# The last 128 rows finished in two column halves, and the edge gathers moved to their loop heads

### Which function is being tuned?

```python
q = (x[sub] @ Wq.T + bq).reshape(-1, 8, 64)
k = (x[obj] @ Wk.T + bk).reshape(-1, 8, 64)
att = ((q * k).sum(-1) / 8).T
scores = zeros((8, n, n)).at[:, sub, obj].set(att)
scores = where(adj == 0, -inf, scores).at[:, di, di].set(1e-07)
factor = softmax(scores, axis=2).sum(axis=0) / 8
out = layernorm(x + factor @ x)
```

### Which lines change?

BY_BANK is 2, the value that was passed before. In the last bank of the last group, chunks 0 to 5 are summed in the bank as before and that sum is closed there. VectorE mixes it into x_row. The last two chunks are multiplied as columns 0 to 255 into ps_cnt and then as columns 256 to 511 into ps_a, and each half is mixed onto x_row by itself, with its own bn_stats. One bn_aggr over both halves gives mean and variance, in place of five small instructions. The shift is gone: the halves are normalised by subtracting the mean and multiplying by rstd, one instruction for each half. Each half is stored by itself, the first by SyncE and the second by ScalarE. On GpSimd the gathers for a tile of edges are issued at the head of the loop that uses them, and no longer at the end of the pass before.

```diff
+BY_BANK = 2
...
+        half_banks = (ps_cnt[:, 0:H // 2], ps_a[:, 1, 0:H // 2])
+        last_halves = (slice(0, H // 2), slice(H // 2, H))
...
             sp.wait_ge(last_made, 1)
-            sp.dma_start(out_rows[GR - 1, :, KB - 1:KB], y_row[:, KB - 1:KB]).then_inc(out_sent, 16)
-
-            sp.wait_ge(out_sent, 16 * (GR - 1 + len(LAST_BANKS)))
+            sp.dma_start(out_rows[GR - 1, :, KB - 1, last_halves[0]], y_row[:, KB - 1, last_halves[0]]).then_inc(out_sent, 16)
+
+            sp.wait_ge(out_sent, 16 * (GR + len(LAST_BANKS)))
...
-            pool.wait_ge(exp_in, 1)
-            nc.gpsimd.tensor_copy(ends[:], edge_sb[:, 0])
-            nc.gpsimd.tensor_copy(g_ends[:], table_row[:, 0:1])
-            pool.drain()
-            gather(x_src, x, 0).then_inc(own_in, 16)
-            gather(x_obj, x, 1).then_inc(obj_in, 16)
-
-            pool.wait_ge(g_sent, 16 * (GR - 1))
-            gather(g_src, g_table, 0, g_ends).then_inc(g_src_in, 16)
+            pool.sem_inc(pair_room, 1)
+            pool.wait_ge(rows_placed, 1)
             with pool.Fori(0, tiles) as a:
+                nc.gpsimd.tensor_copy(ends[:], edge_sb[:, bass.ds(a, 1)].rearrange("p o c -> p (o c)"))
+                nc.gpsimd.tensor_copy(g_ends[:], table_row[:, bass.ds(a, 1)])
                 nc.gpsimd.tensor_copy(late_index[:], late_slot[:, bass.ds(a, 1)])
                 nc.gpsimd.tensor_copy(row_index[:], out_slot[:, bass.ds(a, 1)])
                 pool.drain()
+                gather(x_src, x, 0).then_inc(own_in, 16)
                 with pool.Fori(0, tiles) as b:
-                    n = a * tiles + b
-
-                    pool.wait_ge(pair_room, n + 1)
-                    pool.wait_ge(obj_in, 16 * (n + a) + 16)
-                    nc.gpsimd.tensor_copy(obj_ends[:], edge_sb[:, bass.ds(b + 1, 1)].rearrange("p o c -> p (o c)"))
+
+                    pool.wait_ge(pair_room, a * tiles + b + 1)
+                    nc.gpsimd.tensor_copy(obj_ends[:], edge_sb[:, bass.ds(b, 1)].rearrange("p o c -> p (o c)"))
                     pool.drain()
                     gather(x_obj, x, 1, obj_ends).then_inc(obj_in, 16)
+
+                pool.wait_ge(g_sent, 16 * (GR - 1))
+                gather(g_src, g_table, 0, g_ends).then_inc(g_src_in, 16)
 
                 pool.wait_ge(parts_done, a + 1)
                 pool.sem_inc(late_ready, 1)
@@ -467,16 +467,6 @@
 
                 pool.wait_ge(late_sent, 16 * a + 16)
                 pool.wait_ge(fix_sent, 16 * a + 16)
-                pool.wait_ge(obj_in, 16 * (a * tiles + a + tiles) + 16)
-                nc.gpsimd.tensor_copy(g_ends[:], table_row[:, bass.ds(a + 1, 1)])
-                nc.gpsimd.tensor_copy(obj_ends[:], edge_sb[:, 0])
-                next_ends(a)
-                gather(x_src, x, 0).then_inc(own_in, 16)
-                gather(x_obj, x, 1, obj_ends).then_inc(obj_in, 16)
-                gather(g_src, g_table, 0, g_ends).then_inc(g_src_in, 16)
-
-                pool.wait_ge(own_in, 16 * a + 32)
-                pool.wait_ge(g_src_in, 16 * a + 32)
...
+        def mix_last_part(dve):
+
+            k = KB - 1
+            dve.wait_ge(sel_used, (CH - 1) * (GR - 1) + CH - BY_BANK)
+            dve.wait_ge(late_in[k], 16)
+            nc.vector.scalar_tensor_tensor(x_row[:, k, 0:H], ps_g[k][:], x_row[:, k, H:H + 1], x_row[:, k, 0:H],
+                                           ALU.mult, ALU.add).then_inc(last_part_mixed, 1)
+
+        def mix_last_half(dve, i):
+
+            g, k, half = GR - 1, KB - 1, last_halves[i]
+            dve.wait_ge(half_done, i + 1)
+            dve.wait_ge(last_part_mixed, 1)
+            nc.vector.scalar_tensor_tensor(y_row[:, k, half], half_banks[i], x_row[:, k, H:H + 1], x_row[:, k, half],
+                                           ALU.mult, ALU.add).then_inc(y_made, 1)
+            dve.wait_ge(y_made, KB * g + k + i + 1)
+            nc.vector.bn_stats(half_stats[:, i], y_row[:, k, half]).then_inc(stats_made, 1)
...
-            nc.vector.tensor_scalar(out_slot[:], out_slot_f[:], NONE, None, ALU.add)
+            nc.vector.tensor_scalar(out_slot[:], out_slot_f[:], NONE, None, ALU.add).then_inc(rows_placed, 1)
...
-                    dve.wait_ge(obj_in, 16 * (n + a) + 16)
+                    dve.wait_ge(obj_in, 16 * n + 16)
...
             g, last = GR - 1, KB - 1
-            for i, (k0, k1) in enumerate(LAST_BANKS):
+            for i, (k0, k1) in enumerate(LAST_BANKS[:-1]):
                 mix_last_rows(dve, k0, k1)
                 join_stats(dve, g, k0, k1, g + i)
+                if k1 == last:
+                    mix_last_part(dve)
                 scale_rows(dve, g, k0, k1, g + i)
-            dve.wait_ge(shift_made, g + len(LAST_BANKS))
-            nc.vector.tensor_scalar(y_row[:, last], y_row[:, last], rstd[:, last:KB], shift[:, last:KB], ALU.mult,
-                                    ALU.add).then_inc(last_made, 1)
+            for i in range(2):
+                mix_last_half(dve, i)
+            dve.wait_ge(stats_made, KB * GR + 1)
+            nc.vector.bn_aggr(mean_var[:], half_stats[:].rearrange("p s f -> p (s f)")).then_inc(mv_made, 1)
+            dve.wait_ge(std_made, g + len(LAST_BANKS))
+            nc.vector.reciprocal(rstd[:, last:KB], std[:, last:KB]).then_inc(rstd_made, 1)
+            dve.wait_ge(rstd_made, g + len(LAST_BANKS))
+            for half in last_halves:
+                nc.vector.tensor_scalar(y_row[:, last, half], y_row[:, last, half], mean_var[:, 0:1], rstd[:, last:KB],
+                                        ALU.subtract, ALU.mult).then_inc(last_made, 1)
...
-            for i, (k0, k1) in enumerate(LAST_BANKS):
+            for i, (k0, k1) in enumerate(LAST_BANKS[:-1]):
                 deviations(act, k0, k1, GR - 1 + i)
-                if k1 < KB:
-                    finish_rows(act, GR - 1, k0, k1, GR - 1 + i)
-                    send_rows(act, GR - 1, k0, k1)
+                finish_rows(act, GR - 1, k0, k1, GR - 1 + i)
+                send_rows(act, GR - 1, k0, k1)
+            act.wait_ge(mv_made, GR - 1 + len(LAST_BANKS))
+            nc.scalar.activation(std[:, KB - 1:KB], mean_var[:, 1:2], ACT.Sqrt, bias=eps_col[:], scale=1.0).then_inc(std_made, 1)
+            act.wait_ge(last_made, 2)
+            act.dma_start(out_rows[GR - 1, :, KB - 1, last_halves[1]], y_row[:, KB - 1, last_halves[1]]).then_inc(out_sent, 16)
...
+                            end = NT - TC * by_bank if k == KB - 1 else NT
                             nc.tensor.matmul(ps_g[k][:], w, x_hi[:, n], start=(n == 0), stop=False)
-                            last = nc.tensor.matmul(ps_g[k][:], w, x_lo[:, n], start=False, stop=(n == NT - 1))
+                            last = nc.tensor.matmul(ps_g[k][:], w, x_lo[:, n], start=False, stop=(n == end - 1))
                         if c == CH - 1:
                             last.then_inc(bank_done, 1)
                         if (c, k) in between_banks:
@@ -1323,7 +1344,7 @@
                         between[c]()
                 if by_bank:
                     pe.wait_ge(sel_made, selected(slot(g, CH - 1)))
-                    for k in range(KB):
+                    for k in range(KB - 1):
                         for c in range(CH - by_bank, CH):
                             for t in range(TC):
                                 w = sel[:, c % SEL_BUFS, t, k * P:(k + 1) * P]
@@ -1331,6 +1352,14 @@
                                 nc.tensor.matmul(ps_g[k][:], w, x_hi[:, n], start=False, stop=False)
                                 last = nc.tensor.matmul(ps_g[k][:], w, x_lo[:, n], start=False, stop=(n == NT - 1))
                         last.then_inc(bank_done, 1)
+                    for bank, half in zip(half_banks, last_halves):
+                        for c in range(CH - by_bank, CH):
+                            for t in range(TC):
+                                w = sel[:, c % SEL_BUFS, t, (KB - 1) * P:KB * P]
+                                n = TC * c + t
+                                nc.tensor.matmul(bank, w, x_hi[:, n, half], start=(n == NT - TC * by_bank), stop=False)
+                                last = nc.tensor.matmul(bank, w, x_lo[:, n, half], start=False, stop=(n == NT - 1))
+                        last.then_inc(half_done, 1)
```

More of the change, by code:

```diff
@@ L101, in build @@
         shift = sb("shift", [P, KB], F32)
+        mean_var = sb("mean_var", [P, 2], F32)
+        half_stats = sb("half_stats", [P, 2, 6], F32)
         eps_col = sb("eps_col", [P, 1], F32)
@@ L281, in build @@
         exp_in = sem("exp_in")
+        rows_placed = sem("rows_placed")
         exp_made = sem("exp_made")
@@ L287, in build @@
         last_made = sem("last_made")
+        last_part_mixed = sem("last_part_mixed")
+        half_done = sem("half_done")
         late_ready = sem("late_ready")
@@ L416, in gather @@
                     in_offset=bass.IndirectOffsetOnAxis(ap=ends[:, end:end + 1], axis=0))
-            def next_ends(a):
```

(4 more changed lines are left out.)

### What does the profiler show before the change?

The page is one execution under the profiler, slowest core; times in us unless marked ns, Lnnn a source line. Parts: engine busy times, 40 slices in busy tenths (PEclk is TensorE's granted clock), DMA queues, the critical chain, the costliest instruction groups (busy, mean ns, idle before and its releaser), DMA issues.

```text
span 468.7 us, 6098 instructions
## 1 busy us (share of the span) xinstructions
PE 460.1 (98%) x2155; PEld 210.8 (45%) x2155; DVE 302.0 (64%) x577; ACT 244.3 (52%) x390; POOL 133.4 (28%) x114
## 2 busy tenths in 40 slices
PE   8999999999999999999999999999999999999994
PEld 3444444444444444444444444444454444444442
DVE  6999999952948725975385037731569570795565
ACT  2453777724695933853665216940428580665402
POOL 1003888887888886001000000000002000010022
PEclk9999999999999999999999999999999999999998
DMA  8979999573494974777389506950507691662434
GB/s 290 345 247 415 355 354 343 184 254 98 134 380 139 368 283 139 272 267 259 145 296 397 249 21 268 371 238 0 176 11 246 252 377 62 235 248 78 90 115 157
DMA packets 32720, 107.33 MB, mean 229 GB/s; under 512 B 4850, under 2 KB 4975, under 8 KB 24754
## 3 DMA queue, kind: packets, MB, share of 16 engines
q1 hardware_dynamic: 20338, 86.87, 50.2%
q10 hardware_dynamic: 8912, 17.57, 10.5%
q0 software_dynamic: 3440, 2.51, 3.4%
HBM read 90.05 MB, written 17.30 MB: 229 GB/s over the span
## 4 chain that ended last, share of the span: by engine, by line
PE 94%; DMA 2%; DVE 1%; SPq 1%; ACT 1%; issue 0%; DVEq 0%
PE ps_g L1314 34%; PE ps_g L1315 34%; PE ps_g L1235 9%; PE ps_a L1235 4%; PE ps_b L1235 2%; PE ps_cnt L1235 2%; DMA x_space<-x 2%; PE ps_a L1366 2%; PE ps_g L1332 1%; PE ps_g L1331 1%; SPq L347 1%; PE ps_g L1288 1%; PE ps_g L1287 1%; ACT x_hi L1093 1%; DVE row_max L624 0%; PE ps_a L1352 0%
## 5 line engine op out<-in xcount | busy, mean ns | idle before, releaser
L1315 PE MATMUL ps_g<-x_lo,sel 128*128 128x512 f16 x736 | 278.9, 379 | 0.0
L1314 PE MATMUL ps_g<-x_hi,sel 128*128 128x512 f16 x736 | 278.9, 379 | 0.0
L1114 ACT ACTIVATE sel<-ind,down 128x512 bf16<-128x512 bf16 x246 | 155.4, 709 | 102.0 <-DVE ind L585 69.7
L406 POOL DMA_INDIRECT adj_val_space<-adj_t,adj_index_space x80 | 118.7, 1484 | 63.4 <-DVE adj_index_space L651 39.3
L1314 PEld LDWEIGHTS ps_g<-x_hi,sel 128*128 128x128 bf16 x736 | 72.1, 98 | 85.7 <-issue 0.5
L1315 PEld LDWEIGHTS ps_g<-x_lo,sel 128*128 128x128 bf16 x736 | 72.0, 98 | 85.9 <-issue 0.7
L585 DVE TENSOR_SCALAR ind<-adj_raw 128x2048 bf16<-128x2048 f32 x62 | 77.3, 1248 | 13.3 <-ACT sel L1114 6.6
L602 DVE TENSOR_TENSOR count<-count,ind 128x2048 bf16<-128x2048 bf16 x50 | 61.2, 1225 | 1.6
L1093 ACT ACTIVATE x_hi<-x_space,up 128x512 f16<-128x512 f32 x32 | 20.8, 712 | 38.4 <-DVE up L635 38.4
L521 DVE SCALAR_TENSOR_TENSOR y_row<-g_row,w_off,x_row 128x512 f32<-128x512 f32 x28 | 20.7, 740 | 29.8 <-ACT x_row L1162 21.8
L433 POOL COPY ends<-edge_sb 128x2 int32<-128x2 int32 x1 | 0.2, 182 | 134.5 <-DVE row_top L816 134.5
(11 more groups left out here) (266 smaller groups left out, 337.1 us busy)
## 6 DMA issues: line engine op xcount, KB each, us to landing
adj_raw<-adj_t SPq DMA_DIRECT2D x62, 1024.0 KB, 6.6
x_row<-x SPq DMA_DIRECT2D x8, 1024.0 KB, 5.4
x_space<-x SPq DMA_DIRECT2D x7, 1024.0 KB, 14.1
g_table<-g_row ACTq DMA_DIRECT2D x7, 1024.0 KB
out<-y_row ACTq DMA_DIRECT2D x7, 1024.0 KB, 9.1
adj_raw<-adj_t SPq DMA_DIRECT2D x8, 256.0 KB, 5.1
adj_val_space<-adj_t,adj_index_space POOLq DMA_INDIRECT x80, 5.2
row_table<-x_row ACTq DMA_DIRECT2D x1, 1026.0 KB, 7.7
```

The source lines that it names most:

```text
L406: pool.indirect_dma_start(out=adj_val[:, c:c + 1], out_offset=None, in_=adj_flat, in_offset=bass.IndirectOffsetOnAxis(ap=adj_index[:, c:c ...
L1114: nc.scalar.activation(sel[:, s % SEL_BUFS, t], ind[:, s % IND_BUFS, t], ACT.Copy, scale=down[:, n:n + 1]).then_inc(sel_made, 1)
L1314: nc.tensor.matmul(ps_g[k][:], w, x_hi[:, n], start=(n == 0), stop=False)
L1315: last = nc.tensor.matmul(ps_g[k][:], w, x_lo[:, n], start=False, stop=(n == NT - 1))
```

### What were the times without the change?

| | |
|---|---|
| median of 3 runs | 471.2 us |
| the profiled execution, its own time | 470.42 us |
| its span | 468.7 us |
| PE busy | 460.1 us, 98% of the span |
| DVE busy | 302.0 us, 64% |
| ACT busy | 244.3 us, 52% |
| PE in the chain that ended last | 94% |
| gathers by L414 in the last 12 us, issued at | 457.81, 459.11 and 460.39 us |

### What did the forecast say?

TensorE was taken to bound the kernel until its last product, with a serial tail of about 6 us behind it. Aggregation 0.45, shift 0.2 and store 0.3, less 0.05 for scaling, with rounding made -0.75: 470.4 us, range 469.6 to 471.3.

### What happened to the run time?

Change in run time: -0.20%.

| | before | after |
|---|---|---|
| median of 13 runs | 471.2 us (470.62 to 471.91) | 470.15 us (469.44 to 470.78) |
| ratio | 1 | 0.9980, 95% interval 0.9973 to 0.9987 |
| the profiled execution, its own time | 470.42 us | 470.78 us |
| its span | 468.68 us | 469.03 us |
| VectorE starts mixing the third bank | 459.31 us | 460.46 us |

The change made the kernel 1.05 us faster. The profiled execution of after happened to be one of its longer ones, so the two spans can't be subtracted. It reached the third bank 1.15 us later than the one of before. From there on the two can be laid side by side, and the tail is 0.80 us shorter.

A forecast was written before the change was run, and what follows sets the result against it.

The forecast's parts named there:

- the column halves: Last bank's two halves: VectorE, not TensorE, sets the pace; they end about 464.4 us, near 464.23 before, nothing won.
- one aggregation in place of five small VectorE operations: Between the last statistics and the deviation: saves about 0.45 us of the 0.70.
- no shift: Between the deviation and the scaling: dropping the shift saves 0.2 us of the 0.42.
- the mixing ahead: VectorE mixing six chunks of the last bank: adds 0.75 us, from about 461.45 to 462.2 us.
- the third bank's two scaling steps follow until about 462.6: VectorE, after mixing six chunks ends at 462.2 us: the third bank's two scaling steps run until about 462.6.
- The half operations: VectorE on the last bank: a half mix takes 0.46 us and half statistics 0.43.
- Two scalings: End of the tail: two scalings in place of one give back 0.05 us.
- The halved store: Last store: storing half as many bytes last saves some 0.3 us of 2.1.
- The three gathers of the last 12 us: Last 12 us: they feed nothing that the end waits for; leaving them out is worth about nothing.
- The way to slower: Second store on ScalarE's queue: if the queue causes 3.8 us against 2.1, the time is 472.4 us; slower had chance 0.06.

### Why was the prediction nearly right?

The tail is the stretch from VectorE's start on the third of the last four banks to the end of the span. The forecast was 470.4 us, by a tail 0.75 us shorter; measured were 470.15 us and, in the trace, a tail 0.80 us shorter. That the two tails agree within 0.05 us is in part luck. One part, the column halves, was 0.29 us better than forecast, and the others together 0.24 us worse, rounding of the forecast included.

**The main cause.** The last 128 rows' statistics reach the scaling through fewer small operations in a row. With the last three gathers gone, which feed nothing, and one aggregation in place of five small VectorE operations and no shift, but nothing halved, the tail took 8.74 us against 9.36 with the gathers moved alone: 0.62 of the 0.80 us. The time was 470.29 us, beside 471.01 with the gathers moved alone and 471.09 for the kernel before. The trace of the changed kernel splits it: from the last statistics to the deviation it takes 0.28 us where it took 0.70, and from the deviation to the scaling 0.23 where it took 0.42. The prediction had 0.45 and 0.20 for the 0.42 and 0.19. No run parts the two.

**Column halves.** In the changed kernel VectorE first mixes the last bank's sum of six chunks into x_row (the mixing ahead, 512 columns), and then each column half of the last two chunks' product. The forecast was that VectorE and not TensorE would set the pace of the halves, so that nothing is won up to the end of the last statistics, and even 0.17 us lost (464.4 against 464.23). The pace was seen rightly: in the changed kernel the second half is mixed 0.42 us after its product has ended, and with the mixing ahead cut to one column of 512 it still began 3.64 us after the third bank's mixing, 0.19 after its product's end. The size was off: 0.12 us were won. With multiplication, mixing and statistics taken back to whole banks the tail was 8.68 us, 0.11 more than with the halves. With the mixing ahead moved in front of the second bank, the stretch from the product's end to the end of the span was 4.97 us against 5.12. The step that failed is "the third bank's two scaling steps follow until about 462.6". They were priced at 0.4 us, about the 0.42 that lay between ScalarE's deviation and the scaling before the change, where the scaling waits for both. Behind the 0.75 us mixing the first of them started 0.08 us before the mixing was over, and the first half, which needs neither of them, started 0.08 us after the second: it began 463.46 - 463.27 = 0.19 us after the mixing's end. That is 0.2 of the 0.29 us between forecast and trace; the rest is that the mixing ahead began 2.06 us after the third bank's start and not 2.14. The half operations took 0.48 and 0.43 us, as worked out (0.46 and 0.43).

**Two scalings.** Said to give back 0.05 us, they cost 0.18: 0.73 us against 0.55. The prediction gave no row for the 0.05. A scaling of 256 columns took 0.41 us, and the second began 0.09 before the first was over, so little of its fixed part was hidden. With multiplication and mixing of whole banks, the second scaling ended 0.19 us later than the single one.

**The halved store.** Said to save 0.3 us. From the scaling's end to the end of the span it was 2.49 us before and 2.24 after, and 2.48 against 2.23 with whole-bank mixing on both sides: 0.25 saved each time. Together with the second scaling it was worth 0.06: tails of 8.68 us with both and 8.74 with neither. The prediction had put the pair at 0.25.

**Gathers.** The three gathers of the last 12 us were said to be worth nothing, and were: with the gathers moved and nothing else changed it was 471.01 us beside 471.09, with a tail of 9.36 against 9.37.

**The way to slower.** It was to put the second half's store on ScalarE's queue, where the third bank's store had taken 3.8 us and the same bytes on SyncE's 2.1. With the gathers moved alone the third bank's store landed in 2.1 us, and in the changed kernel the halves took 1.8 us on both queues. It was the traffic. The Trainium skill, in "DMA: Bandwidth & Descriptors", section "Issuing engines are not separate DMA queues", says that DMAs started by ScalarE, SyncE or GpSimd run on the same 16 engines and interleave; the traces agree, since 3.8 us became 2.1 when GpSimd's gathers left and nothing on ScalarE's side was changed.

**What stays open.** The tail was 0.80 us shorter in both traces of the change, and the time 1.05 and 1.41 us. The 95% interval of the first series, 0.61 to 1.27 us, holds 0.80; that of the second, five executions, begins at 0.99. With the gathers moved alone, with one aggregation and no shift besides, with two scalings and stores on top, and with the whole change but one column mixed ahead, the time moved against the kernel before by 0.08, 0.80, 0.72 and 1.13 us, where the tails moved by 0.01, 0.63, 0.69 and 1.03. With the mixing ahead moved earlier the time moved by 0.68, less than the tail (0.80 and 0.15 more). So time and tail part in both directions. The traces show where executions differ. The same eight products of TensorE, in before and in the two traces of the change:

```profile
318.04 1.04 PE L1361 MATMUL ps_a<-ident,x_space 128*128 128x128 f32 x8
319.20 1.04 PE L1390 MATMUL ps_a<-ident,x_space 128*128 128x128 f32 x8
318.48 1.04 PE L1390 MATMUL ps_a<-ident,x_space 128*128 128x128 f32 x8
```

They start 1.16 and 0.44 us later than before, and the third bank 1.15 and 0.43 us later. Between these two points the three executions agree within 0.01 us; what parts them, two executions of one kernel too, arose ahead of 318 us. Some of it is TensorE's waits for ScalarE's weights in the first 50 us: 0.61 and 0.63 us in the first trace of the change, 0.25 and 0.54 in the second, one of 0.42 in before. Whether the change saves anything ahead of the tail isn't settled; no trace shows it.

### What carries over to other kernels?

Behind the last product, count the operations that wait for each other before the bytes that they move: here one aggregation in place of five one-column operations, and no shift, were worth 0.62 us, and halving mixing, statistics and the multiplication under them 0.11. When a piece of work is split so that one engine can start earlier, check first when the next engine is free; the halves' products ended at 462.16 and 463.91 us, and VectorE took them up at 463.46 and 464.33. And a split at the very end has to pay for its second fixed part: two scalings cost 0.19 us and the halved store won 0.25, which leaves 0.06.

### What did the runs show of the hardware?

- VectorE started an operation before the one ahead of it had ended, where it needed nothing of it: the reciprocal started at 463.19 us with the mixing ending at 463.27, the first half at 463.46 with the shift ending at 463.54, and the second half's mixing at 464.33 with the first half's statistics ending at 464.41. Three times 0.08 us. An operation that needs the result of the one ahead started 0.03 to 0.04 us after its end in the same rows, as the statistics do behind the mixing (463.98 against 463.94).
- A product of 256 columns takes half the time of one of 512, nearly, at the same granted clock of 1.00: the first half's 16 products are 462.00 - 460.26 = 1.74 us, 0.109 us each, against 3.45/16 = 0.216. Two halves of 16 products cost 3.48 us where sixteen whole ones cost 3.45. The weights were loaded twice as often, at 98 ns each, and stayed hidden.
- With no gather in flight, stores of 128, 256 and 512 KB landed in 1.8, 2.1 and 2.8 us, those of 128 KB two at a time. Halving the bytes of the last one saves 0.3 us by these times and 0.25 by the end of the span. The Trainium skill, in "DMA: Bandwidth & Descriptors", section "Anatomy of one DMA — SWDGE (gpsimd) path", gives a fixed part of about 2.0 us and bytes over 436 GB/s for DMAs from GpSimd. By that the 128 KB less would save an estimated 0.3 us, which these stores from SyncE and ScalarE show as well, but their fixed part is smaller: with that slope the three times leave an estimated 1.5 to 1.6 us.
